# Attention scores over full row groups, more filler matmuls in the lead-in, and bulk loads on another DMA queue

## What was changed

The maxima now contract over 61 rows and the scores over 64 rows of a row group instead of 33 and 36; the three rows with the maximum sit at 61 to 63, and the query rows between 32 and 61 are set to zero (the key rows there were already ones). In the lead-in two filler matmuls follow a maximum instead of one, in the first eight turns too where no projection follows; they write to other banks, and the four fillers ahead of the loop are gone. The maxima run nine ahead instead of seven, the row of maxima is transposed one step earlier, and the fill before the first maximum has 21 matmuls instead of 26. The weights of the MLP and the other bulk loads are issued by GpSimd instead of SyncE, and a few stores and loads on SyncE change places.

```diff
--- before.py
+++ after.py
@@ -52,14 +52,14 @@
 PARTS = 3
 HALVES = 2
 ROWS = DH * HALVES * HALVES
-TROWS = ROWS + 1
-MROWS = TROWS + PARTS
 GROUP = 64
+MROWS = GROUP
+TROWS = MROWS - PARTS
 PAIR = HG // 2
 QT = C // P
 TURNS = HG * QT
-LEAD = 7
-TSTEP = 5
+LEAD = 9
+TSTEP = 4
 PER = 4
 STEPS = PER * KT
 ITERS = U_ALL // PER
@@ -95,7 +95,7 @@
 
 JOBS = [("k", 0), ("k", 1), ("q", 0), ("q", 1), ("k", 2), ("k", 3), ("q", 2), ("q", 3)]
 EARLY = 4
-WARM, FILL = 9, 26
+WARM, FILL = 9, 21
 
 
 def head_of(t):
@@ -312,25 +312,18 @@
             sp.wait_ge(k_first, STORE_INC)
             load_k(0, 0)
             sp.wait_ge(split_low, 4)
+            sp.wait_ge(rows_in[0][0], LOAD_INC[0])
             for i in range(HALVES):
                 store_q(1, i, 0, NG, q_out[1])
+            sp.wait_ge(q_out[1], STORE_INC)
+            load_q(0, 0, 1)
             for j in range(HALVES):
                 store_k(0, j, 1, NG, k_out[0])
             for i in range(HALVES):
                 store_q(0, i, 1, NG, q_out[0])
-            sp.wait_ge(q_out[1], STORE_INC)
-            load_q(0, 0, 1)
             sp.wait_ge(k_out[0], STORE_INC)
             sp.wait_ge(q_out[0], STORE_INC)
             load_rows(1, 1)
-
-            for dst, src in ((w_sb[:, SLICE["w1"], :], w1T), (w_sb[:, SLICE["w2"], :], w2T),
-                             (w_sb[:, SLICE["h1"]:SLICE["h1"] + MT, :], h1T.rearrange("(k p) o -> p k o", p=P)),
-                             (w_sb[:, SLICE["h2"]:SLICE["h2"] + MT, :], h2T.rearrange("(k p) o -> p k o", p=P)),
-                             (w_sb[:, SLICE["w3"], :].rearrange("p (k o) -> p k o", k=MT),
-                              w3T.rearrange("(k p) o -> p k o", p=P))):
-                sp.dma_start(dst, src).then_inc(in_w, 16)
-            load_max(0, 0)
             sp.wait_ge(split_late, 2)
             for j in range(HALVES):
                 store_k(1, j, 0, NG, k_out[1])
@@ -338,15 +331,7 @@
                 sp.wait_ge(split_late, 3 + c)
                 for i in range(HALVES):
                     store_q(QC + c, i, 0, NG, q_out[QC + c])
-            sp.wait_ge(job_done, len(JOBS))
-            sp.dma_start(bo_bc[:], bo.partition_broadcast(P)).then_inc(in_mid, 16)
-            sp.dma_start(wo_sb[:], woT).then_inc(in_mid, 16)
-            for dst, src in ((s3_bc[:], w3s.partition_broadcast(P)),
-                             (s_sb["w1s"][:], w1s), (s_sb["w2s"][:], w2s),
-                             (s_sb["h1s"][:], h1s), (s_sb["h2s"][:], h2s)):
-                sp.dma_start(dst, src).then_inc(in_ffn, 16)
-            sp.dma_start(xres[:], x.rearrange("(t p) d -> p t d", p=P)).then_inc(in_mid, 16)
-
+            load_max(0, 0)
             sp.wait_ge(k_out[1], STORE_INC)
             for c in (2, 3):
                 sp.wait_ge(q_out[c], STORE_INC)
@@ -636,6 +621,21 @@
                                         ALU.subtract).then_inc(split_late, 1)
             split_max(0, 0)
             pool.wait_ge(v_ready, NC_)
+
+            for dst, src in ((w_sb[:, SLICE["w1"], :], w1T), (w_sb[:, SLICE["w2"], :], w2T),
+                             (w_sb[:, SLICE["h1"]:SLICE["h1"] + MT, :], h1T.rearrange("(k p) o -> p k o", p=P)),
+                             (w_sb[:, SLICE["h2"]:SLICE["h2"] + MT, :], h2T.rearrange("(k p) o -> p k o", p=P)),
+                             (w_sb[:, SLICE["w3"], :].rearrange("p (k o) -> p k o", k=MT),
+                              w3T.rearrange("(k p) o -> p k o", p=P))):
+                pool.dma_start(dst, src).then_inc(in_w, 16)
+            pool.dma_start(bo_bc[:], bo.partition_broadcast(P)).then_inc(in_mid, 16)
+            pool.wait_ge(job_done, len(JOBS))
+            pool.dma_start(wo_sb[:], woT).then_inc(in_mid, 16)
+            for dst, src in ((s3_bc[:], w3s.partition_broadcast(P)),
+                             (s_sb["w1s"][:], w1s), (s_sb["w2s"][:], w2s),
+                             (s_sb["h1s"][:], h1s), (s_sb["h2s"][:], h2s)):
+                pool.dma_start(dst, src).then_inc(in_ffn, 16)
+            pool.dma_start(xres[:], x.rearrange("(t p) d -> p t d", p=P)).then_inc(in_mid, 16)
 
             def split_w(n):
 
@@ -736,7 +736,7 @@
             def no_rows(slot):
 
                 for r in range(2):
-                    at = slice(r * GROUP + ROWS, r * GROUP + TROWS)
+                    at = slice(r * GROUP + ROWS, (r + 1) * GROUP)
                     nc.vector.memset(qx[at, slot].bitcast(F32), 0.0).then_inc(rows_set, 1)
 
             nc.vector.memset(hf[:, 0, 0:C // 2], 0.0).then_inc(warm_set, 1)
@@ -961,10 +961,10 @@
 
         @block.tensor
         def _(pe):
-            def busy(n):
+            def busy(n, bank):
 
                 for _ in range(n):
-                    nc.tensor.matmul(ps[:, PV_BANK, :], nonzero[:, 0, 0:P], nonzero[:, 0, :], start=True, stop=True)
+                    nc.tensor.matmul(ps[:, bank, :], nonzero[:, 0, 0:P], nonzero[:, 0, :], start=True, stop=True)
 
             def job(n):
 
@@ -976,7 +976,7 @@
                                  xT_sb[:, c * C:(c + 1) * C], start=True, stop=True).then_inc(job_done, 1)
 
             pe.wait_ge(warm_set, 1)
-            busy(WARM)
+            busy(WARM, T_BANK)
             pe.wait_ge(in_k, 16)
             job(0)
             job(1)
@@ -991,8 +991,8 @@
                                            xT_sb[:, c * C + t * P:c * C + (t + 1) * P], wv_sb[:],
                                            start=True, stop=True)
                 ins.then_inc(v_proj, 1)
-            pe.wait_ge(split_low, 3)
-            busy(FILL)
+            pe.wait_ge(split_low, EARLY)
+            busy(FILL, T_BANK)
 
             def turn(i, t, half):
 
@@ -1059,18 +1059,19 @@
             for t in range(TURNS + LEAD):
                 turn(0, t, 0)
                 turn(0, t, 1)
-                if t < 2 * EARLY:
-                    if t % 2 == 1:
-                        job(EARLY + t // 2)
+                if t >= 2 * EARLY:
+                    if t == 2 * EARLY:
+                        pe.wait_ge(proj_ready, 1)
+                    busy(2, ST_BANK[0])
+                elif t % 2 == 1:
+                    job(EARLY + t // 2)
                 else:
-                    if t == 2 * EARLY:
-                        pe.wait_ge(proj_ready, EARLY)
-                    busy(1)
+                    busy(2, T_BANK)
                 if t == TURNS + 2:
 
                     pe.wait_ge(ident_ready, 3)
+                    pe.wait_ge(proj_ready, EARLY)
                     turn_max(0, 0)
-            busy(4)
             pe.wait_ge(rows_set, 4)
             pe.wait_ge(ones_set, 5)
             for h in HEADS:
```

## What the kernel has to compute

```python
q, k, v = (proj(wq, bq), proj(wk, bk), proj(wv, bv))      # B=2, H=16, L=1024, Dh=8
scores = jnp.einsum('bhqd,bhkd->bhqk', q, k) * scale      # scale = 1/sqrt(16)
attn = jax.nn.softmax(scores, axis=-1)
out = jnp.einsum('bhqk,bhkd->bhqd', attn, v)
x = _layernorm(x + einsum(out, wo) + bo)
h = silu(x @ w1 * s1) * (x @ w2 * s2)
h = gelu(h @ h1 * t1);  h = gelu(h @ h2 * t2)
x = _layernorm(x + h @ w3 * s3)
```

## The kernel as it stood

| | before |
|---|---|
| time, median of 2 | 721.45 us |
| the profiled execution: its time | 726.55 us |
| the profiled execution: its span | 724.7 us |
| TensorE (PE) busy | 698.1 us (96%) |
| VectorE (DVE) busy | 413.4 us (57%) |
| ScalarE (ACT) busy | 376.7 us (52%) |
| GpSimd (POOL) busy | 162.9 us (22%) |
| mean granted TensorE clock | 0.619 of full |
| share of PE in the chain that ended last | 89% |

### Its profile

The page is one execution under the profiler, slowest core; times in us unless marked ns, Lnnn a source line. Parts: engine busy times, 40 slices in busy tenths (PEclk is TensorE's granted clock), DMA queues, the critical chain, the costliest instruction groups (busy, mean ns, idle before and its releaser), DMA issues.

```text
span 724.7 us, 9297 instructions
## 1 busy us (share of the span) xinstructions
PE 698.1 (96%) x2886; PEld 290.8 (40%) x2897; DVE 413.4 (57%) x469; ACT 376.7 (52%) x709; POOL 162.9 (22%) x206
## 2 busy tenths in 40 slices
PE   9899999999999999999999999999999888889994
PEld 4334344343434434343343434434333334334553
DVE  7674656556565555656555565556652358753456
ACT  2203555455555555555555554545544586686652
POOL 6200000000000000000000000572825035565543
PEclk9655555555555555555555555555555899999999
DMA  7927001100300030030003000201101000000001
GB/s 180 262 85 239 3 1 32 29 2 0 60 0 1 1 59 1 0 56 3 1 0 59 0 1 21 39 14 23 34 1 29 27 10 6 1 2 2 3 18 44
DMA packets 17510, 24.46 MB, mean 34 GB/s; under 512 B 4480, under 2 KB 8960, under 8 KB 17472
## 3 DMA queue, kind: packets, MB, share of 16 engines
q1 hardware_dynamic: 16832, 23.29, 13.9%
q10 hardware_dynamic: 640, 0.66, 0.4%
HBM read 14.89 MB, written 7.47 MB: 31 GB/s over the span
## 4 chain that ended last, share of the span: by engine, by line
PE 89%; ACT 5%; DVE 2%; DMA 2%; issue 1%; POOL 0%; ACTq 0%; SPq 0%; POOLq 0%; DVEq 0%
PE ps L1051 32%; PE ps L1009 28%; PE ps L1038 12%; PE ps L1148 12%; PE ps L967 1%; ACT arena L539 1%; ACT arena L487 1%; PE ps L975 1%; ACT arena L545 1%; PE ps L1091 1%; DMA qx<-parts_q 1%; ACT prt L525 1%; DMA xT_sb<-in_xT 1%; PE ps L1021 0%; ACT L441 0%
## 5 line engine op out<-in xcount | busy, mean ns | idle before, releaser
L768 DVE TENSOR_REDUCE negmax<-ps 128x1 f32<-128x1024 f32 x256 | 302.4, 1220 | 219.2 <-PE ps L1009 219.2
L487 ACT ACTIVATE arena<-ps 128x512 f32<-128x512 f32 x512 | 265.7, 598 | 210.3 <-PE ps L1038 209.9
L1038 PE MATMUL ps<-qx,kx 36*128 36x512 f32 x512 | 284.3, 701 | 4.0 <-ACT arena L487 4.0
L1009 PE MATMUL ps<-kx,qx 33*128 33x512 f32 x512 | 266.1, 668 | 2.1 <-DMA qx<-parts_q 1.0
L1051 PE MATMUL ps<-arena,v_pad 128*32 128x512 f32 x1024 | 242.3, 1039 | 0.0
L1009 PEld LDWEIGHTS ps<-kx,qx 33*128 33x128 f32 x512 | 144.4, 316 | 197.0 <-DVE negmax L768 176.1
L1038 PEld LDWEIGHTS ps<-qx,kx 36*128 36x128 f32 x512 | 137.0, 301 | 46.1 <-ACT arena L487 13.3
L1148 PE MATMUL ps<-arena,w_first 128*128 128x512 bf16 (+1 forms) x376 | 85.1, 384 | 2.2 <-ACT hf L530 1.0
L621 POOL TENSOR_TENSOR mpart<-negmax,zeros 128x16 bf16<-128x16 f32 x16 | 3.8, 240 | 361.1 <-DVE negmax L768 361.1
L684 POOL TENSOR_TENSOR arena<-hf,arena 128x512 bf16<-128x512 f32 (+1 forms) x47 | 60.0, 1287 | 53.2 <-ACT arena L545 53.1
L874 DVE TENSOR_TENSOR hf<-hf,arena 128x512 f32<-128x512 f32 x48 | 38.9, 813 | 40.6 <-ACT arena L539 40.6
(11 more groups left out here) (74 smaller groups left out, 284.3 us busy)
## 6 DMA issues: line engine op xcount, KB each, us to landing
kx<-parts_k SPq DMA_DIRECT2D x32, 128.0 KB, 3.6
qx<-parts_q SPq DMA_DIRECT2D x60, 64.0 KB, 3.7
parts_q<-prt SPq DMA_DIRECT2D x3, 512.0 KB, 5.1
parts_q<-arena SPq DMA_DIRECT2D x3, 512.0 KB, 5.3
xT_sb<-in_xT SPq DMA_DIRECT2D x4, 256.0 KB, 4.0
w_sb<-in_h1T SPq DMA_DIRECT2D x1, 1024.0 KB, 7.8
w_sb<-in_h2T SPq DMA_DIRECT2D x1, 1024.0 KB, 9.4
xT_sb<-arena SPq DMA_DIRECT2D x28, 32.0 KB
```

The source lines that it names most:

```text
L487: nc.scalar.activation(probs[:, k % 2, h, :], ps[:, ST_BANK[h], :], ACT.Exp, scale=SCALE).then_inc(exp_done, 1)
L768: nc.vector.tensor_reduce(negmax[:, t // TURNS % 2, h * QT + q:h * QT + q + 1], ps[:, bank:bank + 2, :], AX.XY, ALU.max, negate=True)\
L1009: ins = nc.tensor.matmul(ps[:, MAX_BANK + 2 * (t % 2) + half, :], qx[at, slot, qc, h, q * P:(q + 1) * P], kx[at, slot, h, half * C:(half + ...
L1038: nc.tensor.matmul(ps[:, ST_BANK[h], :], kx[at, slot, h % PAIR, kt * P:(kt + 1) * P], qx[at, slot, qc, h % PAIR, :], start=True, stop=True)\
```

## Measured

Run time went down by 24.0%.

The changed kernel takes 549.59 us (median of two, 549.3 to 549.88) against 721.45 us; the ratio is 0.760 with a 95% interval of 0.757 to 0.764. The profiled execution has a span of 548.1 us, 176.6 us less than before. Where the runs of a kernel fall into two groups some per cent apart, its ratio is taken from the shorter ones.

The account below looks back on a forecast made before the run. The prediction took attention to be bound by TensorE at half clock; some 125 steps, each 1.32 us shorter at full clock, give 165 us, so 721 - 165 = 556 us, range 540 to 650 us.

Parts of the forecast that it names:

- What bounds attention: Attention, 58 to 568 us: TensorE at granted clock 0.50, busy 508 of 510 us; VectorE has 282 us, ScalarE 268.
- Why the rows: Scores and maxima in attention: filling 61 and 64 of 64 rows instead of 33 and 36 brings the clock back.
- The rows cost nothing: Scores and maxima in attention: a matmul's columns stay the same, so the added rows cost nothing themselves.
- The step: Attention loop: a step falls from 4.07 to 2.75 us; some 125 steps give back 165 us.
- The lead-in: Before the loop: stays near VectorE's pace, with bulk loads not what the loop waited for; counted as nothing.
- The other side: Attention: zero rows don't count, clock stays 0.50, extra fillers cost time; 730 up to 740 us; chance of slower 0.10.

Follow-up runs that it names:

- a kernel with the same code up to the loop's last quarter: Changed kernel with 36 and 33 rows again, plus 128-row filler matmuls in the first 12 steps of the attention loop's last quarter: 703.71 us, one run.
- the run that entered the loop at full clock: Changed kernel with 36 and 33 rows again, plus twenty 128-row filler matmuls between the row of maxima's arrival and the first score: 742.04 us, one run.

## Review

### Why the prediction was right

**The main cause.** The kernel was bound by TensorE at half clock for all of attention, and widening the scores' and maxima's contractions with zero rows brought TensorE back to 2.4 GHz there, so that a step of the loop went from 4.07 to 2.66 us. With only these rows added to the kernel before it took 559.7 us, ratio 0.773; with everything else of the change and the old 36 and 33 rows it took as long as before, ratio 1.001.

**What bounds attention.** The prediction named TensorE at a granted clock of 0.50 (busy 508 of 510 us), not its amount of work. That held: VectorE's idle time ahead of the maxima fell by 168 us with the same maxima.

**Why the rows.** The prediction read it from one place of the old trace: the clock had come back behind eight bf16 matmuls whose moving operand fills 128 partitions, though they fill one column of the array only, while scores and maxima at full occupation had not raised it in 500 us. The reading was right, but that place did not prove it: products with 128 rows ran in every step at 0.50, and eight out-projection matmuls with 128 rows, at 560.65 us of the old trace, had not brought the clock back. The runs with and without the added rows prove it. One run with 64 rows for the scores but 33 for the maxima suggests that it is graded: the clock returned about 17 us behind the first score, against 7 to 8.4 us in three traces with all of the rows. The Trainium skill ("TensorE: Matmul & The Clock Gate", Part 1: The HAM clock gate) puts the clock down to how busy the engine has been and has sustained matmul activity release it. By busy time this trace says otherwise: 99.7% busy for 510 us at 0.50, and at 1.00 with the same matmuls on more rows. The measurement decides.

**The rows cost nothing.** Right: at half clock the first scores of the loop show 0.79 us with 36 rows and with 64.

**The step.** It was taken as 2.75 us and came out as 2.66 us, so the gain of a step was put too small. 125 steps times 4.07 - 2.66 are 176 us, where the prediction counted 165; from the first score to the end of the last product the two traces differ by 174.2 us. The 0.10 us a step that were allowed for two maxima on top of the old 2.65 us aren't there: with maxima a step takes 2.66 us, without 2.64 us, and VectorE needs only 2.44 us of it. About 2 us of the gain are not had, as the loop starts with 7 us at half clock.

**The lead-in.** It was counted as nothing and gave 2.3 us. But the prediction gave the fillers a part in the mechanism, and they have none that counts. With the two fillers and the 61 rows the clock held from 20 to 50 us, and then TensorE waited 7.0 us for the row of maxima, which the change issues behind six stores and beside the bulk loads; the clock was lost there anyway. With the fillers and loads of before, and only the rows and the leads changed, the kernel takes 547.9 us, no more than with the whole change, and its first score stands at 56.3 us against 57.2, so the idle time mostly takes the place of slower work. That the moved loads and stores cause the 7 us is argued from their order and from DMA engines at a busy share of 1.02 in that stretch; no run changed them alone.

**What the prediction didn't see.** It had no term for the leads, the maxima nine ahead instead of seven and their row one step earlier. Beside the rows they are worth 12 us: with the rows alone the kernel took 559.7 us, with the leads too 547.9 us. With the rows alone TensorE waited for the row of maxima 15 times, 6.0 us in all, and eight steps took 22.25 us instead of 21.47, which makes 10.8 us over the loop. The last of these waits, 0.88 us near the end of attention, was followed by 17 us at half clock, an estimated 17.1 x (1 - 2.66 / 4.07) = 5.9 us. Against both, the loop starts 5.6 us later with the leads. So the 2.75 us a step of the prediction lies between 22.25 / 8 = 2.78 us without the leads and 21.47 / 8 = 2.68 us with them, the step that holds the transposition counted in, and that it came near for the changed kernel owes something to a term that it did not have. Before the change, with 4.07 us a step, the row of maxima was always there in time: the old trace has no such wait.

**The other side.** A clock that stays at 0.50, since zeros might not count, was priced at 730 to 740 us, with 16 more fillers; the code has 27 more and nine fewer, so 18, which by the same price is 731 us. Zeros do count. With the old rows and the rest of the change, which is what that case amounts to, nine of eleven runs took 719 to 726 us and two 739 to 742; so the price held for the two, and for most it was too high, because it took the lead-in to be at half clock. In the traced run of 738.9 us it was, from 20 us on, and the first score stood at 74.6 us; in a trace of a kernel with the same code up to the loop's last quarter the clock held to 53 us, and the first score stood at 56.2 us. That the nine went the same way is argued from their mean clock, 0.64 against 0.62.

### What to carry to other kernels

Read the granted clock before the busy share: an engine at 96% busy and half clock looks like a compute bound and is not one. Where short contractions leave rows of the array empty, rows of zeros cost no time here and brought the clock up; try that alone first, as it is an edit of three lines. Once the clock is up, look again at what was early enough at half clock: here the row of maxima came late with the rows alone, and moving it and the maxima earlier was worth 12 us. Then look for short waits of TensorE, above all where the work is thin, since one of 0.88 us was followed here by 17 us at half clock.

### What the runs showed of the hardware that was not expected

- Raising and holding are different. Steps with 36 and 33 rows ran at 0.50 for 500 us, yet at 1.00 for about 30 us when 128-row fillers had raised the clock first and then stopped.
- Rows that are zero in one operand count for the clock like others, and so do fillers whose operands are all zeros: twenty of them raised it from 0.50 to 1.00 at about 78 us in the run that entered the loop at full clock.
- A wait of 0.88 us near the end of attention, where steps have no maxima, was followed by about 17 us at half clock, 14 of them with PE busy for 13.48 us. In three traces without that wait the clock held over the same stretch; earlier waits in the same loop, of up to 0.6 us and in steps with maxima, cost no clock.
- The same matmuls keep the clock in one execution and lose it in another. In a lead-in with 33-row maxima and two fillers behind each, it fell at about 20 us in two traces, where TensorE had stood idle for 1.09 and 1.27 us before the first maximum, and held to about 52 and 53 us in two others, where it had stood idle for 0.73 and 0.32 us. With 61-row maxima it held at that place behind 1.24 and 1.44 us.
